# First attention task's row maxima computed inside the token stage's turns 6 to 15, the second task's first units in its drain

### What does this kernel compute?

```python
h = tok_ref(x, ...)                                   # (4, 512 * 4, 256) embeddings, projected
h = h + attn_ref(layernorm(h), ...)                   # q, k: exp features; S carried over chunks; rms; Wo
# the softmax part, ffn_ref(layernorm(h)):
for e in range(4):                                    # a quarter of the tokens each
    xn = layernorm(x[:, e*n:(e+1)*n, :]); m = 256 // 2**e
    qs.append(xn[..., :m] @ q_w[:, :m].T + q_b)       # the same for k and v
attn = softmax((q @ k.T) * 256 ** -0.5)               # per batch and head, over all 2048 keys
out_e = (attn @ v)[:, sl_e, :m] @ o_w[:m, :m].T + o_b[:m]   # padded to 256, plus x
```

### What does the change do?

The 64 units of task 0 go into turns 6 to 15 of the token stage: 6, 5 and 5 in each three turns from 6 to 14, one query group (16 units, one head's keys) per three turns, and 16 in turn 15. The first 8 units of task 1 go into turn 16, the drain. The transposes of the negated maxima go there too, each a turn or so after its group. Queries and keys of batch 0 are read back from DRAM from turn 5 on, those of tasks 0 and 1 in slots 0 to 3 before turn 16. Buffers of both stages are now shared: `o_nt` and `xn_t` become one buffer, as do `xn_f` and `o_n`, and `x1_t`, `emb_t[0]`, `s_wq` and `s_wk` lie in buffers of the attention stage. The attention stage starts with the scores of task 0. The core of the diff:

```diff
+        FIRST = BLOCKS - 10
+        first_units = [(0, i) for i in range(NMAX)] + [(1, i) for i in range(QB * LEAD)]
+        spots, made = {}, [0]
+        def at(n, spot, count, turned=None):
+            spots[n, spot] = [("neg", 0, turned)] if turned is not None else []
+            spots[n, spot] += [("max",) + u for u in first_units[made[0]:made[0] + count]]
+            made[0] += count
+        for n in range(FIRST, BLOCKS - 1):
+            for c, count in enumerate(((2, 1, 2, 1), (2, 1, 1, 1), (2, 1, 1, 1))[(n - FIRST) % 3]):
+                r = (n - FIRST) // 3
+                at(n, f"tokens{c}", count, r - 1 if r and c == 0 and (n - FIRST) % 3 == 0 else None)
+        for c in range(4):
+            if c:
+                at(BLOCKS - 1, f"scores{c}", 2)
+            at(BLOCKS - 1, f"tokens{c}", (3, 2, 2, 3)[c], 2 if c == 0 else None)
+        at(BLOCKS, "normed", 2, 3)
+        at(BLOCKS, "projected", 6)
@@ SyncE, token stage @@
+                    if n == E:
+                        sp.wait_ge(sem("hi_stored"), 16 * qk_before(E))
+                        sp.wait_ge(sem("lo_stored"), 16 * qk_before(E))
+                        sp.wait_ge(sem("v2_stored"), 16 * E)
+                        first_queries(0)
+                        first_keys(0, 3)
...
+                        sp.wait_ge(*filled("max", 0, KT * r - 1))
+                        first_keys(r, 3)
+                        if r >= 2:
+                            first_rows(r - 2)
+                    if n == BLOCKS - 2:
+                        sp.wait_ge(*filled("v", BLOCKS - 1, 1))
+                        sp.wait_ge(sem("o_t_done"), 4 * (BLOCKS - 1))
+                        first_queries(1)
+                        for j in range(3):
+                            first_keys(j, j)
+                        for j in range(4):
+                            first_values(j)
@@ TensorE, token stage @@
+                def first_maxima(n, spot):
+                    for what, g, i in spots.get((n, spot), []):
+                        out = claim(what, g, i)
...
+                        qt, j = i // QB, i % QB
+                        k = ks[3 if g == 0 else 0]
+                        fill(pe.matmul(out[:, :], qs[g][0:ROWS, qt * P:qt * P + P],
+                                       k[0:ROWS, j * NB:j * NB + NB], start=True, stop=True), what, g, i)
...
                     if now:
                         chunk_tokens(n, 0)
+                    first_maxima(n, "tokens0")
@@ VectorE, token stage @@
+                def first_maxima(n, spot):
+                    for what, g, i in spots.get((n, spot), []):
...
+                        dve.wait_ge(*filled(what, g, i))
+                        dve.tensor_reduce(part_max[:, r % 2, qt, j:j + 1], bank_of(what, g, i)[:, :], AX.X, ALU.max)\
+                            .then_inc(emptied(what, g, i)[0], 1)
...
                         new_state(n, 0)
+                    first_maxima(n, "tokens0")
+                    if now:
                         squares(n, 0)
@@ TensorE, attention stage @@
-                for i in range(NMAX + QB * LEAD):
-                    max_unit(i // NMAX, i % NMAX)
-                    if i % KT == QB - 1 and i > KT:
-                        r = i // KT - 1
...
-                        maxima(0, r, score_bank[(NU - QB + r) % 3])
-                pe.wait_ge(sem("ones_made"), 1 + SLOTS)
                 for g in range(TASKS):
                     turn(g)
@@ VectorE, attention stage @@
-                for i in range(NMAX + QB * LEAD):
-                    reduce_unit(i // NMAX, i % NMAX)
                 for g in range(TASKS):
                     turn(g)
```

More of the change, by code:

```diff
@@ L27 @@
 MK = [[128, 128], [128], [64], [32]]
+KT = T // P
+QB = T // NB
+NMAX = KT * QB
+LEAD = 2
 class Chain:
@@ L111, in token_stage @@
         s_proj = [sb(f"s_proj{i}", [P, 3, D], F32R) for i in range(2)]
-        s_wq, s_wk, s_wv, s_wo, s_fq, s_fk, s_fv = (
+        s_wv, s_wo, s_fq, s_fk, s_fv = (
             [sb(f"{n}{i}", [P, KD, D], F32R) for i in range(2)]
-            for n in ("s_wq", "s_wk", "s_wv", "s_wo", "s_fq", "s_fk", "s_fv"))
+            for n in ("s_wv", "s_wo", "s_fq", "s_fk", "s_fv"))
+        qs, ks, vs = shared["qs"], shared["ks"], shared["vs"]
+        weights = [v[:, :, :].rearrange("p a b -> p (a b)").bitcast(F32R).rearrange("p (k n) -> p k n", k=KD)
+                   for v in vs]
+        s_wq, s_wk = weights[0:2], weights[2:4]
+        emb_t = [ks[0][:, 0:3 * NB].rearrange("p (k n) -> p k n", k=3), sb("emb_t1", [P, 3, NB], F32R)]
+        x1_t = [qs[1][:, KD * NB * i:KD * NB * i + KD * NB].rearrange("p (k n) -> p k n", k=KD) for i in range(2)]
         state = sb("state", [P, 4, P])
@@ L146, in token_stage @@
         lo = sb("lo", [P, 4, NB], F32R)
-        xn_t = [sb(f"xn_t{i}", [P, KD, NB], F32R) for i in range(2)]
+        o_nt = xn_t = [sb(f"normed_t{i}", [P, KD, NB], F32R) for i in range(2)]
         combined = [four[:, i, 0:D] for i in range(4)]
@@ L177, in token_stage @@
         normed = sb("normed", [P, TB, D])
-        x1_t = [sb(f"x1_t{i}", [P, KD, NB], F32R) for i in range(2)]
-        feat_q = sb("feat_q", [P, 2, 4, NB])
-        feat_k = sb("feat_k", [P, 2, 4, NB])
+        feat_q, feat_k = ([shared[name], sb(name + "1", [P, 4, NB])] for name in ("feat_q", "feat_k"))
+        neg = sb("first_neg", [P, 2, 2, QB])
+        max_parts = sb("first_parts", [P, QB, 2])
+        neg_rows = sb("first_rows", [8, QB, P], F32R)
+        part_max = shared["part_max"]
         v_sb = sb("v_sb", [P, 2, TB, D])
@@ L190, in token_stage @@
         o_n = sb("o_n", [P, TB, D])
-        o_nt = [sb(f"o_nt{i}", [P, KD, NB], F32R) for i in range(2)]
         h1 = sb("h1", [P, TB, D])
         resid = sb("resid", [P, TB, D])
-        xn_f = sb("xn_f", [P, KD, NB])
+        xn_f = o_n[:, :, :].rearrange("p t d -> p (t d)").rearrange("p (k n) -> p k n", k=KD)
         newton = sb("newton", [P, TB * H])
@@ L213, in tiles_before @@
             return sum(NK[i % E] for i in range(n))
+        FIRST = BLOCKS - 10
+        ROWS, NEG = 3 * DH, 3 * DH + 2
+        first_units = [(0, i) for i in range(NMAX)] + [(1, i) for i in range(QB * LEAD)]
[14 more added lines that the diff above has]
+        at(BLOCKS, "projected", 6)
+        assert made[0] == len(first_units)
         def bank_order(n):
             old, new, far = n - 1 >= 0, n + 1 < BLOCKS, n + 2 < BLOCKS
-            order = []
+            here = lambda spot: spots.get((n, spot), [])
+            order = here("scores0")
             if far:
-                order += [("emb_t", n + 2, k) for k in range(3)]
+                order = order + [("emb_t", n + 2, k) for k in range(3)]
             if new:
-                order += [("feature", n + 1, 0)]
+                order = order + [("feature", n + 1, 0)]
             if far:
-                order += [("h", n + 2, 0)]
+                order = order + [("h", n + 2, 0)]
+            order = order + here("tokens0")
             if old:
                 order += [("o_nt", n - 1, k) for k in range(KD)]
+            order += here("normed") + here("scores1")
             if far:
@@ L230, in bank_order @@
             if old:
-                order += [("attn_out", n - 1, half) for half in range(2)]
-            if new:
-                order += [("feature", n + 1, 1), ("feature", n + 1, 2), ("v", n + 1, 0), ("feature", n + 1, 3)]
+                order += [("attn_out", n - 1, 0)]
+            order += here("tokens1")
+            if old:
+                order += [("attn_out", n - 1, 1)]
+            order += here("projected") + here("scores2")
+            if new:
+                order += [("feature", n + 1, 1), ("feature", n + 1, 2), ("v", n + 1, 0)]
+            order += here("tokens2")
+            if new:
+                order += [("feature", n + 1, 3)]
+            order += here("scores3")
             if old:
                 order += [("xn_t", n - 1, k) for k in range(NK[(n - 1) % E])]
+            order += here("second")
             if new:
@@ L238, in bank_order @@
             if old:
-                order += [("qk", n - 1, j) for j in QK[(n - 1) % E]]
+                order += [("qk", n - 1, QK[(n - 1) % E][0])]
+            order += here("tokens3")
+            if old:
+                order += [("qk", n - 1, j) for j in QK[(n - 1) % E][1:]]
                 order += [("v2", n - 1, half) for half in range(2)]
@@ L242, in bank_order @@
                 order += [("x1_t", n + 2, k) for k in range(KD)]
+            order += here("end") + here("last")
             return order
@@ L301, in _, with first_queries, first_keys, first_values @@
                         residual(n - 1)
+                    if n == BLOCKS - 1:
+                        pool.wait_ge(*filled("h", BLOCKS - 1, 1))
+                        pool.wait_ge(sem("o_t_done"), 4 * (BLOCKS - 1))
+                        pool.wait_ge(sem("resid_ready"), n)
+                        for i, k in enumerate(ks):
```

(108 more changed lines are left out.)

106 lines of the change are left out of this document (67 added, 39 removed).

### What does the profiler show before the change?

How to read it: one execution, slowest core, us unless ns; L and a number is a source line. 1 busy time by engine, 2 the same in 40 slices (tenths; PEclk the granted TensorE clock), 3 DMA queues, 4 the chain that set the end, 5 groups by cost and what they waited for, 6 DMA issues and landing times.

```text
span 1663.8 us, 33357 instructions
## 1 busy us (share of the span) xinstructions
PE 1559.0 (94%) x13184; PEld 1035.4 (62%) x13184; DVE 1192.0 (72%) x2796; ACT 903.2 (54%) x1778; POOL 811.3 (49%) x370
## 2 busy tenths in 40 slices
PE   4899999999999999973999999999999999999997
PEld 4778888888888888753455555555545555555532
DVE  3567776777767777773988788878887888868830
ACT  3545555555555555521066666666665666656664
POOL 4011111211111101002158898879887987887886
PEclk9999999999999999995589999999999999989999
DMA  6003223332232211234636666586585666757443
GB/s 128 18 19 94 82 82 82 94 82 81 73 86 76 77 55 41 79 94 116 151 77 159 152 136 152 116 197 128 120 182 120 142 154 137 178 117 163 102 84 70
DMA packets 96523, 178.63 MB, mean 107 GB/s; under 512 B 24988, under 2 KB 58832, under 8 KB 85456
## 3 DMA queue, kind: packets, MB, share of 16 engines
q1 hardware_dynamic: 83840, 102.67, 23.3%
q0 software_dynamic: 11568, 73.01, 21.7%
q10 hardware_dynamic: 960, 0.82, 0.2%
HBM read 66.37 MB, written 47.97 MB: 69 GB/s over the span
## 4 chain that ended last, share of the span: by engine, by line
PE 49%; DVE 3%; ACT 1%; DMA 0%; issue 0%; POOLq 0%; SPq 0%; ACTq 0%; DVEq 0%
PE ab L1408 16%; PE ab L1354 14%; PE ab L1323 13%; DVE part_max L1557 2%; PE ab L1382 2%; PE ab L1366 2%; PE ab L1337 1%; ACT probs L1481 1%; PE ab L1330 0%; DMA ks<-scr_hi 0%; DVE res L1594 0%; POOLq L1198 0%; SPq L1221 0%; DVE wide L1573 0%; DVE inv_rows L1579 0%
## 5 line engine op out<-in xcount | busy, mean ns | idle before, releaser
L1557 DVE TENSOR_REDUCE part_max<-ab 128x1 f32<-128x512 f32 x960 | 594.8, 682 | 130.0 <-PE ab L1323 127.8
L1481 ACT ACTIVATE probs<-ab 128x512 f32<-128x512 f32 x960 | 499.5, 602 | 289.0 <-PE ab L1408 285.0
L1531 POOL TENSOR_TENSOR prob_sum<-prob_sum,probs 128x2048 f32<-128x2048 f32 x118 | 548.8, 4651 | 55.2 <-ACT probs L1481 28.2
L1323 PE MATMUL ab<-ks,qs 96*128 96x512 f32 x960 | 405.8, 436 | 14.1 <-DMA ks<-scr_hi 11.9
L1408 PE MATMUL ab<-qs,ks 98*128 98x512 f32 x960 | 406.9, 430 | 5.0 <-ACT probs L1481 5.0
L1408 PEld LDWEIGHTS ab<-qs,ks 98*128 98x128 f32 x960 | 182.6, 192 | 225.5 <-ACT probs L1481 119.4
L1354 PE MATMUL ab<-probs,vs 128*32 128x512 f32 x1920 | 257.9, 609 | 0.0
L1323 PEld LDWEIGHTS ab<-ks,qs 96*128 96x128 f32 x960 | 191.8, 200 | 75.5 <-DVE part_max L1557 30.4
L271 POOL TENSOR_SCALAR resid<-h,res_scale,shift 128x256 f32<-128x256 f32 x64 | 35.2, 563 | 398.0 <-DVE shift L840 398.0
L120 POOL DMA_INDIRECT emb<-in_emb,index x64 | 61.5, 961 | 249.0 <-PE tb L381 233.3
L873 DVE TENSOR_TENSOR attn_t<-four,mask 128x512 f32<-128x512 f32 x128 | 82.3, 685 | 31.5 <-PE four L453 30.2
(11 more groups left out here) (178 smaller groups left out, 2557.6 us busy)
## 6 DMA issues: line engine op xcount, KB each, us to landing
probs<-probs POOLq DMA_DIRECT2D x59, 1024.0 KB, 7.1
ks<-scr_hi SPq DMA_DIRECT2D x70, 256.0 KB, 5.9
scr_hi<-hi SPq DMA_DIRECT2D x52, 256.0 KB, 3.5
scr_lo<-lo SPq DMA_DIRECT2D x52, 256.0 KB, 3.2
ks<-scr_lo SPq DMA_DIRECT2D x35, 256.0 KB, 6.4
vs<-scr_v SPq DMA_DIRECT2D x35, 256.0 KB, 7.6
scr_v<-v SPq DMA_DIRECT2D x16, 512.0 KB, 4.4
qs<-scr_hi SPq DMA_DIRECT2D x112, 64.0 KB, 7.5
```

The costliest lines, as they stand in the source:

```text
L1323: pe.matmul(max_bank[i % 3][:, :], qs[g % 3][0:ROWS, qt * P:qt * P + P], ks[slot[load_of[g][qt // QB]]][0:ROWS, j * 512:j * 512 + 512], st ...
L1481: act.activation(probs[:, kt % RING, j * 512:j * 512 + 512], score_bank[i % 3][:, :], ACT.Exp, scale=SCALE).then_inc(sem("unit_emptied"), 1)
L1531: pool.tensor_tensor(acc, other, probs[:, kt % RING, :], ALU.add)\
L1557: dve.tensor_reduce(part_max[:, r % 2, qt, j:j + 1], max_bank[i % 3][:, :], AX.X, ALU.max)\
```

### How long did it take before?

| what | value |
|---|---|
| median of 3 runs | 1662.44 us |
| the profiled execution's own time | 1665.5 us |
| its span | 1663.8 us |
| TensorE matmuls busy (PE) | 1559.0 us, 94% |
| VectorE busy (DVE) | 1192.0 us, 72% |
| ScalarE busy (ACT) | 903.2 us, 54% |
| GpSimd busy (POOL) | 811.3 us, 49% |

### What did the forecast say?

VectorE was taken to bound the attention stage's lead-in and TensorE the token stage. The terms -52 + 11.5 + 7 + 8 gave -25.5 us, so about 1637 us, range 1621 to 1655 us.

### Faster or slower?

Change in run time: -1.5%.

The changed kernel takes 1637.88 us (median of 4 runs, 1634.39 to 1644.51) against 1663.15 us before (4 runs). The ratio is 0.985, with a 95% interval of 0.9825 to 0.9875: 1.5% faster.

What follows compares the result with a forecast made beforehand.

Steps and rivals of the forecast that it cites:

- The lead-in: Start of the attention stage: a 5.80 us key load and 72 units waiting on reductions (49.1 us) go, taking off 52 us.
- 48 matmuls at 0.24 us in turns 6 to 14: Token stage, where TensorE is the bound: the 48 units' matmuls add 11.5 us, which nothing hides.
- 7 us for reductions that delay TensorE in those turns: Turns 6 to 14: 33 us of reductions on VectorE, before masks or remainders, now and then delay TensorE, adding 7 us.
- 8 us for turn 15 and the drain: 24 units go where TensorE is increasingly idle; of their reductions' 16.4 us, 8 us count as visible.
- The way to end slower: Token stage: each reduction delays TensorE fully, 60.6 us return, +8.6 us, 1671 us; slower by over 0.5% had chance 0.06.
- VectorE's idle quarter: Late token stage: VectorE busy 104.24 of 140 us, about a quarter free, which argues against reductions delaying TensorE fully.

### Why was the prediction right?

The change makes the kernel 25 us faster because 52.8 us of lead-in at the joint of the two stages go, in which little ran but a load and the first 72 units, 64 of them at the pace of VectorE's reductions; of these 52.8 us, 33.4 come back in the token stage, where the units now stand. With the units left out there and everything else of the change kept, the kernel took 1603.59 us, 0.968 of the time before, against 0.985 with them. The forecast had 26.5 us come back. Point by point:

- **The lead-in, forecast as 52 us taken off.** Before, 52.8 us lay between the first key load and the first score. After, the first score is the first matmul of the stage. Right, though the working was a little off. It had 72 units wait for one another at 0.682 us, 49.1 us in all; in the chain of waits before, 64 reductions follow each other 0.60 us apart, and the last eight units take 4.7 us of TensorE's time. The first of four such rows of reductions, and the start of the eight:

```profile
789.82 9.67 DVE part_max L1557 x16
...
829.98 2.35 PE ab L1323 x4
```

- **48 matmuls at 0.24 us in turns 6 to 14, forecast as 11.5 us that nothing hides.** The turns' extra time that is neither TensorE's idle time nor a lower clock (a stretch's length times one less the granted clock) is 12.7 us against the same turns without units, 13.7 us against the kernel before. That is right within 1 to 2 us as a sum. As a mechanism it is too simple: matmuls cut to 64 columns took only 3.3 us off these turns, since TensorE then waited 2.6 us longer and lost 2.1 us more to the clock.
- **7 us for reductions that delay TensorE in those turns.** This term was mis-sized. Beyond the matmuls these turns lost 11.4 us against the same turns without units (3.4 us of idle time, and 8.0 us because TensorE ran at a lower granted clock), and 9.1 us against the kernel before (5.1 and 4.0 us). The reductions themselves were sized about right: cut to 32 columns, which leaves 0.19 us of 0.68 each, they gave back 5.5 us here. What the estimate left out are two other things. One is the place that a unit takes in the order of the three banks: with nine units moved to another chunk of the same turns, at the same work, TensorE waited 3.6 us less, and the turns were 7.3 us shorter in the one trace of it, though the kernel's time shows no gain. The other is the clock. By the same account it took 11.2 to 15.1 us of these turns in the four traces whose units stand in these places (in two of them with narrower matmuls or reductions), 8.4 us with the nine units moved, and 4.9 and 9.0 us in the two traces without units. The two latter differ by 4.1 us, so the size of what the units cost by the clock is uncertain. In turn 11, for instance, TensorE waits 1.05 us for a bank up to 586.14 us, and from there the granted clock is at 0.50, the 1.2 GHz level, for some 6.5 us. Without the units the clock stays at 1.00 throughout that turn, although TensorE waits there before the same operation, 1.01 us up to 575.28 us; so what makes the clock fall in one of them and not in the other isn't shown. The first four lines are of the changed kernel, the wait and then busy time by stretch, with the clock third from the right; the last is the wait without the units:

```profile
586.14 0.58 PE L62 MATMUL tb<-s_fv,normed_t 64*128 64x256 f32 x1 [1.05 <-DVE lo L1095]
...
585.00:586.00 1.00, 0.10 (x1) 0.00 (x0) 0.96 (x2) 1.00 (x4) 0.00 (x0) 1.00 0.89 244
586.00:587.00 1.00, 0.86 (x4) 0.86 (x5) 1.00 (x3) 1.00 (x3) 0.00 (x0) 0.57 0.06 18
587.00:588.00 1.00, 1.00 (x6) 0.78 (x6) 0.51 (x2) 0.07 (x1) 0.00 (x0) 0.50 1.05 383
...
575.28 0.38 PE L62 MATMUL tb<-s_fv,normed_t 64*128 64x256 f32 x1 [1.01 <-DVE lo L1096]
```

- **8 us for turn 15 and the drain.** It measured 10.6. The reason given was that 24 reductions show in part. Cut to 32 columns, they gave back 2.7 us. A third of the 10.6 us is something else: 3.4 us go with a wait for the fourth head's keys, whose load is issued too late. With the three units that need these keys first moved behind that wait, turn 15 with the drain took 80.1 instead of 83.4 us. Once the linear attention's last output was normalised, the eight units of the drain cost under 1 us: from that point to the attention stage 31.7 us passed, 31.4 before the change, and 30.9 with the units left out. The forecast read TensorE's idle time from the drain alone (7.88 of 20 us busy); in turn 15 up to that point TensorE was busy 28.6 of 41.4 us before the change.
- **The way to end slower, every reduction delaying TensorE by its full length.** It isn't so: with reductions of 32 columns instead of 512 the nine turns shortened by 5.5 us, while VectorE lost 23.9 us of work. So most of that work cost TensorE nothing, as the argument from VectorE's idle quarter had it.

The terms for what comes back were 6.9 us short in all, and this was hidden in the total: differences of 3.5 and 2.6 us in stretches that hold none of the units, and 0.8 us in the lead-in, happened to have the other sign. So it is luck that the forecast total, 1637 us, is within 1 us of the measured 1637.88 us; its terms don't deserve that.

The Trainium skill's page "TensorE: Matmul & The Clock Gate", section "A second HAM failure mode: psum-queue depth-cycling", says that short idle times of TensorE between groups of matmuls, from cycling through PSUM banks, can make its clock swing between the two levels. The trace agrees as far as it goes: the swing in turn 11 stands behind a 1.05 us wait for a bank, but the wait of 1.01 us without the units had no swing behind it.

### What carries over to other kernels?

A lead-in in which one engine works alone is worth moving into a stage that another engine bounds. Don't price it by what the units take on the bounding engine alone: here 48 matmuls of 11.5 us lengthened their turns by 22.8 us, about twice that. Each unit that goes through a shared rotation of buffers moves every later claim by one place, and waits follow (3.4 to 5.1 us here). TensorE also ran at a lower clock in these turns, which cost 4.0 to 8.0 us; that the waits are what lowered it isn't shown. Ask of every read-back when its load can be issued, and put the first user behind that.

### What did the runs show of the hardware?

- A wait of about 1 us doesn't always bring the clock down. In turn 11 of the changed kernel, where 6.5 us at 0.50 followed, TensorE's longest wait was 1.05 us; with the units left out the same turn has a wait of 1.01 us for the same operation, and its mean clock is 1.00.
- A unit's matmul shrinks by less than its columns: cut from 512 to 64 columns, an eighth, it went from 0.48 to 0.28 us in the trace (median of one, with its pipeline), while its weight load stayed at 0.19 us.
- TensorE starts matmuls of 512 columns, those of the scores and of the units among them, 0.23 to 0.24 us apart at the full clock (1.00 from 820.5 to 822.0 us in the trace of the changed kernel) and 0.43 us apart at half of it (0.50 from 812 to 818 us). The Trainium skill's page "TensorE: Matmul & The Clock Gate", section "Back-to-back issue gap", gives N / 2.4 + 2.5 ns and N / 1.2 ns for a single gap, 216 and 427 ns at 512 columns; at half the clock the trace agrees, at the full clock the matmuls here start about a tenth further apart.
